# The two expert outputs of a token sorted by target row, and the first of them added ahead of the last expert's writes

**Profile.** How to read it: one execution, slowest core, us unless ns; L and a number is a source line. 1 busy time by engine, 2 the same in 40 slices (tenths; PEclk the granted TensorE clock), 3 DMA queues, 4 the chain that set the end, 5 groups by cost and what they waited for, 6 DMA issues and landing times.

```text
span 521.3 us, 12304 instructions
## 1 busy us (share of the span) xinstructions
PE 331.5 (64%) x3468; PEld 303.8 (58%) x3468; DVE 433.4 (83%) x1323; ACT 313.1 (60%) x713; POOL 300.2 (58%) x285
## 2 busy tenths in 40 slices
PE   1665849485674828230089999999999999900000
PEld 1554839375564827130069999999999999800000
DVE  5688888999998899989359999999999999901997
ACT  3588687878797754129667767767776776500000
POOL 2000057676687777776507787777777777773000
PEclk9878878787979887655579999999999999965555
DMA  7507355861413111113237664654544442113996
GB/s 208 162 5 279 116 188 142 139 171 37 132 42 126 42 41 53 51 51 94 74 62 101 108 99 101 110 96 104 94 89 99 87 97 63 53 41 93 333 345 196
DMA packets 115313, 58.98 MB, mean 113 GB/s; under 512 B 63995, under 2 KB 108960, under 8 KB 115252
## 3 DMA queue, kind: packets, MB, share of 16 engines
q1 hardware_dynamic: 97872, 36.63, 30.2%
q0 software_dynamic: 8640, 16.87, 11.1%
q10 hardware_dynamic: 8740, 4.72, 3.0%
HBM read 25.85 MB, written 23.94 MB: 96 GB/s over the span
## 4 chain that ended last, share of the span: by engine, by line
POOL 33%; issue 20%; PE 19%; DVE 13%; ACT 7%; DMA 2%; DVEq 1%; POOLq 1%; SPq 0%; ACTq 0%
POOL expert_out L387 24%; POOL expert_rows L375 9%; PE bank L616 5%; DVE X L1113 4%; PE bank L607 4%; ACT S L429 4%; PE bank L591 2%; PE bank L598 2%; PE bank L632 2%; DVE S L825 2%; ACT S L436 1%; PE bank L625 1%; DVEq L1113 1%; DVE stats L783 1%; POOLq L387 1%
## 5 line engine op out<-in xcount | busy, mean ns | idle before, releaser
L387 POOL DMA_INDIRECT expert_out<-y_sb,tag x142 | 158.1, 1113 | 60.7 <-issue 42.7
L550 ACT ACTIVATE S<-bank,b1T,inv 128x256 f32<-128x256 f32 x284 | 137.4, 563 | 60.1 <-PE bank L715 60.0
L375 POOL DMA_INDIRECT expert_rows<-pack_even,target_even x64 | 69.3, 1083 | 88.0 <-DVE target_even L912 69.4
L729 PE MATMUL bank<-w2h,adj_sb 128*128 x568 | 100.2, 219 | 1.4 <-DVE hl L1084 1.3
L731 PE MATMUL bank<-w2h,hl 128*128 x568 | 99.8, 219 | 0.0
L730 PE MATMUL bank<-w2l,adj_sb 128*128 x568 | 99.8, 219 | 0.0
L713 PE MATMUL bank<-xT,w1h 128*128 128x256 f16 x284 | 78.3, 276 | 29.9 <-DMA xT<-expert_rows 29.9
L1084 DVE SCALAR_TENSOR_TENSOR hl<-S,scale,adj_sb 128x1024 f16<-128x1024 f32 x71 | 91.2, 1284 | 2.5
L375 POOL DMA_INDIRECT expert_rows<-pack_odd,target_odd x64 | 69.2, 1081 | 25.9 <-issue 20.3
L714 PE MATMUL bank<-xT,w1h 128*128 128x256 f16 x284 | 78.3, 276 | 0.0
L715 PE MATMUL bank<-xT,w1l 128*128 128x256 f16 x284 | 78.2, 275 | 0.0
(11 more groups left out here) (153 smaller groups left out, 657.8 us busy)
## 6 DMA issues: line engine op xcount, KB each, us to landing
adj_sb<-in_adj_dram SPq DMA_DIRECT2D x8, 1024.0 KB
wf<-expert_out SPq DMA_DIRECT2D x32, 256.0 KB, 6.1
X<-in_x_dram SPq DMA_DIRECT2D x8, 512.0 KB
out_dram<-X ACTq DMA_DIRECT2D x16, 256.0 KB, 5.6
expert_out<-y_sb,tag POOLq DMA_INDIRECT x142
wf<-in_L_ffn_W_dram SPq DMA_DIRECT2D x1, 2048.0 KB, 11.8
xT<-expert_rows SPq DMA_TRANSPOSE x71
tag<-expert_rows SPq DMA_DIRECT2D x71, 1.0 KB
```

Source lines behind the costliest of these rows:

```text
L375: pool.indirect_dma_start(rows_d[:, :], bass.IndirectOffsetOnAxis(ap=targets[b % 2][:, c, t:t + 1], axis=0), packs[b % 2][:, c, t, :], Non ...
L387: pool.indirect_dma_start(y_d[:, :], bass.IndirectOffsetOnAxis(ap=tag[:, s % TS, half, :].bitcast(U32), axis=0), y_sb[:, s % YR, half * P: ...
L550: ins = act.activation(hid[:, k, c * T:(c + 1) * T], Z[k][c // 2][:, (c % 2) * T:(c % 2 + 1) * T], ACT.Gelu, bias=b1T[:, bass.ds(e * C + c ...
L729: pe.matmul(y, hh[:, u % 4, at], hi, start=(c == 0), stop=False)
```

**Old kernel.**

- median of 3 runs: 521.5 us
- profiled execution: time, span: 523.02 us, 521.3 us
- VectorE (DVE) busy: 433.4 us, 83%
- TensorE (PE) busy: 331.5 us, 64%
- ScalarE (ACT) busy: 313.1 us, 60%
- GpSimd (POOL) busy: 300.2 us, 58%
- L387 POOL, indirect writes of expert_out: 142 times, 1113 ns
- L1113 DVE, adds to X: 128 times, 347 ns

**Reference program.**

```python
def _L0_ffn_ref(x, Wg, bg, W1, b1, W2, b2):
    TOP_K = 2
    B, L, D = x.shape
    E = W1.shape[0]
    xf = x.reshape(-1, D)
    gate_logits = xf @ Wg + bg
    top_w, top_i = jax.lax.top_k(gate_logits, TOP_K)
    top_w = jax.nn.softmax(top_w, axis=-1)
    w_dense = jnp.sum(jax.nn.one_hot(top_i, E, dtype=xf.dtype) * top_w[..., None], axis=1)
    out = jnp.zeros_like(xf)
    for e in range(E):
        h = jax.nn.gelu(xf @ W1[e] + b1[e], approximate=False)
        out = out + w_dense[:, e:e + 1] * (h @ W2[e] + b2[e])
    return out.reshape(B, L, D)

x = x + _L0_gnn_ref(_layernorm(x, axis=-1), adj, L0_gnn_W, L0_gnn_a)
x = x + _L0_ffn_ref(_layernorm(x, axis=-1), L0_ffn_Wg, L0_ffn_bg, L0_ffn_W1, L0_ffn_b1, L0_ffn_W2, L0_ffn_b2)
```

**Modification.** Of a token's two target rows the smaller now goes to slot 0 and the larger to slot 1, so slot 0 always holds an expert of 0 to 6. `swapped` records where that turns the two choices round, and `w_slot` holds the weights by slot. `early_landed` holds, for each semaphore of the ring, the count at which all tiles of experts 0 to 6 have landed; after that SyncE reads the half of slot 0 in four DMAs. ScalarE copies it in 16 chunks from SBUF to PSUM, and VectorE adds it to `X` from there. The half of slot 1 is read in 16 chunks after all tiles have landed. The rows of `expert_out` are ordered by partition first (`(k p t)`), and the loops of the end are unrolled.

```diff
--- before.py
+++ after.py
@@ -58,7 +58,7 @@
     LAG = 3
     FC = 16
     FT = TT // FC
-    YS = 8
+    YH = 4
     assert D == P and GT == 2 and C == 4
 
     x_v = x.rearrange("b (t p) d -> p (b t) d", p=P)
@@ -67,7 +67,7 @@
     rows_d = nc.dram_tensor("expert_rows", [E * RS + SPARE * T, ROW], F32).ap()
     parts_d = rows_d.bitcast(F16)
     y_d = nc.dram_tensor("expert_out", [2 * TOK, D], F32).ap()
-    y_v = y_d.rearrange("(k t p) d -> p k t d", k=2, p=P)
+    y_v = y_d.rearrange("(k p t) d -> p k t d", k=2, p=P)
 
     with ExitStack() as ctx:
         def sb(name, shape, dt=F32):
@@ -153,6 +153,11 @@
         targets = [sb("target_even", [P, 2, BT], U32), sb("target_odd", [P, 2, BT], U32)]
         gap = sb("gap", [P, TT])
         wts = sb("wts", [P, 2, TT])
+        swapped = sb("swapped", [P, TT])
+        w_slot = sb("w_slot", [P, 2, TT])
+        slot_pad = sb("slot_pad", [P, YR])
+        early = sb("early", [P, YR], I32)
+        early_landed = sb("early_landed", [P, YR], I32)
 
         cnt = sb("cnt", [P, E])
         cnt_i = sb("cnt_i", [P, E], I32)
@@ -174,7 +179,8 @@
         hl = sb("hl", [P, 4, C * T], F16)
         y_sb = sb("y_sb", [P, YR, T])
 
-        yf = wf[:, :].rearrange("p (s c t d) -> p s c t d", s=YS, c=2, t=FT)
+        y_low = wf[:, :].rearrange("p (q n) -> p q n", q=FC)
+        y_high = [w[:, :].bitcast(F32).rearrange("p (t d) -> p t d", d=D) for w in (w1h, w1l, w2h, w2l)]
 
         s_const = sem("s_const")
         s_wl = sem("s_wl")
@@ -234,8 +240,11 @@
         s_y = sem("s_y")
         s_ys = sem("s_ys")
         s_ysc = [sem(f"s_ysc{i}") for i in range(YR)]
-        s_yl = [sem(f"s_yl{i}") for i in range(YS)]
-        s_fin0 = sem("s_fin0")
+        s_early = sem("s_early")
+        s_ylow = [sem(f"s_ylow{i}") for i in range(YH)]
+        s_yhigh = [sem(f"s_yhigh{i}") for i in range(FC)]
+        s_lifted = sem("s_lifted")
+        s_low = sem("s_low")
         s_fin = sem("s_fin")
         s_out = sem("s_out")
         s_vturn = sem("s_vturn")
@@ -333,19 +342,22 @@
                 for s in range(s0, min(s0 + ES, NT)):
                     load(s, rows[s - s0])
 
+            sp.wait_ge(s_early, 1)
+            landed_rows = [sp.value_load(early_landed[0:1, k:k + 1], min_val=16, max_val=16 * TH * (NT // YR + 1))
+                           for k in range(YR)]
+            for k in range(YR):
+                sp.wait_ge(s_ysc[k], landed_rows[k])
+                sp.sem_inc(s_sturn, 1)
+            for q in range(YH):
+                at = slice(q * (TT // YH), (q + 1) * (TT // YH))
+                sp.dma_start(y_low[:, q * (FC // YH):(q + 1) * (FC // YH), :].rearrange("p q (t d) -> p (q t) d", d=D),
+                             y_v[:, 0, at, :]).then_inc(s_ylow[q], 16)
+
             for k in range(YR):
                 sp.wait_ge(s_ysc[k], 16 * TH * len(range(k, NT, YR)))
-
-            def load_y(q, k):
-                for c in range(2):
-                    sp.dma_start(yf[:, k, c, :, :], y_v[:, c, bass.ds(q * FT, FT), :]).then_inc(s_yl[k], 16)
-
-            for k in range(YS):
-                load_y(k, k)
-            with sp.Fori(1, FC // YS) as r:
-                for k in range(YS):
-                    sp.wait_ge(s_fin, r * YS + (k + 1 - YS))
-                    load_y(r * YS + k, k)
+            for q in range(FC):
+                sp.dma_start(y_high[q // 4][:, q % 4 * FT:(q % 4 + 1) * FT, :], y_v[:, 1, q * FT:(q + 1) * FT, :]
+                             ).then_inc(s_yhigh[q], 16)
 
         @block.gpsimd
         def _(pool):
@@ -365,7 +377,9 @@
                       allow_small_or_imprecise_dtypes=True)
             pool.iota(region[:, :, :], pattern=[[0, BT], [RS, E]], base=0, channel_multiplier=0,
                       allow_small_or_imprecise_dtypes=True)
-            pool.iota(y_row[:, :, :], pattern=[[TOK, 2], [P, TT]], base=0, channel_multiplier=1)
+            pool.iota(y_row[:, :, :], pattern=[[TOK, 2], [1, TT]], base=0, channel_multiplier=TT)
+            pool.iota(slot_pad[:, :], pattern=[[-1, YR]], base=YR - 1, channel_multiplier=0,
+                      allow_small_or_imprecise_dtypes=True)
             pool.iota(tau[:, :], pattern=[[1, TAB]], base=0, channel_multiplier=0,
                       allow_small_or_imprecise_dtypes=True).then_inc(s_const, 1)
 
@@ -558,9 +572,16 @@
                     gelu(s, es[s - s0])
 
 
-            with act.Fori(0, FC) as q:
+            act.wait_ge(s_g, 2 * NT)
+            for q in range(FC):
+                if q % (FC // YH) == 0:
+                    act.wait_ge(s_ylow[q // (FC // YH)], 16)
+                if q >= 4:
+                    act.wait_ge(s_low, q - 3)
+                act.activation(bank[1 + q % 4][:, :], y_low[:, q, :], ACT.Copy).then_inc(s_lifted, 1)
+            for q in range(FC):
                 act.wait_ge(s_fin, q + 1)
-                act.dma_start(out_v[:, bass.ds(q * FT, FT), :], X[:, bass.ds(q * FT, FT), :]).then_inc(s_out, 16)
+                act.dma_start(out_v[:, q * FT:(q + 1) * FT, :], X[:, q * FT:(q + 1) * FT, :]).then_inc(s_out, 16)
             act.wait_ge(s_out, 16 * FC)
 
         @block.tensor
@@ -884,6 +905,7 @@
                 choose(oh2, m2, f2, None, 0)
                 dve.tensor_tensor(picks[:, :, :], oh1[:, :, :], oh2[:, :, :], ALU.add).then_inc(s_picks, 1)
                 dve.tensor_tensor(gap[:, bass.ds(l * BT, BT)], m2[:, :], m1[:, :], ALU.subtract)
+                dve.tensor_tensor(swapped[:, bass.ds(l * BT, BT)], f1[:, :], f2[:, :], ALU.is_lt)
 
             def picks_total(l):
                 dve.wait_ge(s_picks, l + 1)
@@ -909,7 +931,8 @@
                 dve.wait_ge(s_phi, l + 1)
                 dve.scalar_tensor_tensor(lo, xn2[:, :, :], X_SCALE, hi, ALU.mult, ALU.subtract)
                 dve.tensor_copy(pack[:, :, :, D].bitcast(U32), y_row[:, :, bass.ds(l * BT, BT)])
-                dve.tensor_copy(target[:, :, :], target_f[:, :, :]).then_inc(s_pack, 1)
+                dve.tensor_tensor(target[:, 0, :], target_f[:, 0, :], target_f[:, 1, :], ALU.min)
+                dve.tensor_tensor(target[:, 1, :], target_f[:, 0, :], target_f[:, 1, :], ALU.max).then_inc(s_pack, 1)
 
             def maximum(n, full, landed):
                 dve.wait_ge(landed, 16)
@@ -1068,6 +1091,14 @@
             lt(dve.tensor_scalar(wts[:, 1, :], gap[:, :], 1.0, None, ALU.add))
             lt(dve.reciprocal(wts[:, 0, :], wts[:, 1, :]))
             lt(dve.tensor_tensor(wts[:, 1, :], gap[:, :], wts[:, 0, :], ALU.mult))
+            lt(dve.tensor_tensor(gap[:, :], wts[:, 1, :], wts[:, 0, :], ALU.subtract))
+            lt(dve.tensor_tensor(swapped[:, :], swapped[:, :], gap[:, :], ALU.mult))
+            dve.tensor_tensor(w_slot[:, 0, :], wts[:, 0, :], swapped[:, :], ALU.add)
+            dve.tensor_tensor(w_slot[:, 1, :], wts[:, 1, :], swapped[:, :], ALU.subtract)
+            lt(dve.tensor_scalar(early[:, :], slot_pad[:, :], cum[:, 3, E - 2:E - 1], None, ALU.add))
+            lt(dve.tensor_scalar(early[:, :], early[:, :], YR.bit_length() - 1, None, ALU.arith_shift_right))
+            dve.tensor_scalar(early_landed[:, :], early[:, :], float(16 * TH), 16.0, ALU.mult, ALU.max
+                              ).then_inc(s_early, 1)
             dve.wait_ge(s_tab, 1)
 
             for n in range(2 * E):
@@ -1103,20 +1134,20 @@
                 outputs(u, es[u])
 
 
-            def finish(q, k, loaded):
-                dve.wait_ge(s_yl[k], loaded)
-                for c, done_ in enumerate((s_fin0, s_fin)):
-                    if c:
-                        dve.wait_ge(s_fin0, q + 1)
-                    for t in range(FT):
-                        xt = X[:, bass.ds(q * FT + t, 1), :].rearrange("p o d -> p (o d)")
-                        last = dve.scalar_tensor_tensor(xt, yf[:, k, c, t, :], wts[:, c, bass.ds(q * FT + t, 1)], xt,
-                                                        ALU.mult, ALU.add)
-                    last.then_inc(done_, 1)
-
-            with dve.Fori(0, FC // YS) as r:
-                for k in range(YS):
-                    finish(r * YS + k, k, r * 32 + 32)
+            def add(q, slot_, y):
+                for t in range(FT):
+                    n = q * FT + t
+                    last = dve.scalar_tensor_tensor(X[:, n, :], y[:, t, :], w_slot[:, slot_, n:n + 1], X[:, n, :],
+                                                    ALU.mult, ALU.add)
+                return last
+
+            for q in range(FC):
+                dve.wait_ge(s_lifted, q + 1)
+                add(q, 0, bank[1 + q % 4][:, :].rearrange("p (t d) -> p t d", d=D)).then_inc(s_low, 1)
+            for q in range(FC):
+                dve.wait_ge(s_low, q + 1)
+                dve.wait_ge(s_yhigh[q], 16)
+                add(q, 1, y_high[q // 4][:, q % 4 * FT:(q % 4 + 1) * FT, :]).then_inc(s_fin, 1)
 
 
 # ---- launch: one core; inputs and output as the reference has them ----
```

**Predicted.** The prediction took VectorE to set the pace of the kernel's end, with the DMA engines coming level after the change. It summed 521.5 - 17.5 + 3.3 = 507, less a little for the reads: 506 us, range 500 to 512.

**Outcome.** Run time went down by 3.4%.

The changed kernel takes 506.0 us, the median of four runs (503.99 to 506.93), against 522.75 us for the kernel before in the same comparison. The ratio is 0.966 (95% interval 0.963 to 0.970), so it is faster by 3.4%: 17.5 us by the ratio, 16.8 us by the two medians. The profiled execution took 503.99 us, the fastest of the four, with a span of 502.3 us.

The account below looks back on a forecast made before the run.

Parts of the forecast that it names:

- the end would shrink by 16 to 18 us: End of the kernel: 64 adds, about 19.5 us in place of 37.7, would be left, saving about 16 to 18 us.
- the adds fit in the gap: VectorE's 22.77 us idle before the last adds: 64 adds take about 20 us, from 458 to 478, just inside.
- 19.5 us of adds: End of the kernel: the 64 adds left for VectorE take about 19.5 us, at 2.34 us for eight.
- 24 us of reads and stores: End of the kernel: 4.2 MB read and 4.2 MB stored take 24 us at 345 GB/s, level with VectorE.
- longer runs of bytes might help: Reads at the end: longer runs of bytes in each read may help, taking a little off 507 us.
- The way to slower: Writes to expert_out 32 KB apart land slowly; 142 GpSimd instructions wait 0.2 us each: about 534 us; chance of slower 0.03.
- The 2.6 us set down for two more small operations: Sorting in each of eight batches, where VectorE is busiest: a comparison and another operation, 0.16 us each, cost 2.6 us.
- The handful of operations behind the tile table: Operations after the tile table: they fall where VectorE waits anyway, so no cost was set down.
- The 0.8 us forecast for slower writes: GpSimd's writes while VectorE works: some 1.35 us instead of 1.29 an instruction, 14 times, costing 0.8 us.
- 3.3 us of costs: Total given back across the kernel: 2.6 us for sorting and 0.8 us for slower GpSimd writes, entered as 3.3 us.
- 521.5: Time in us of the kernel before, from which the prediction's sum started.

**Why the prediction was right, and which of its steps were not.**

**The main cause.** The kernel went from 522.75 to 506.0 us because VectorE, which sat idle at the end of the expert stage while GpSimd still wrote the last tiles (22.8 us before, 6.5 now), does 64 of its 128 last adds in that time, those of slot 0 (the smaller target row of each token). With everything else of the change kept and only the early read held back until all tiles have landed, the kernel took 521.8 us; with it, 506.0. So 15.8 of some 17 us are this overlap. The prediction said so, and that the end would shrink by 16 to 18 us; from the start of GpSimd's last write to the end of the span it went from 46.7 to 29.3 us, 17.4 less.

**Whether the adds fit in the gap.** It was forecast that they run from 458 to 478 us. They ran from 462.8 to 479.3. The start was missed by 4.8 us: 64 of the 71 tiles belong to experts 0 to 6, so their last write is only number 128 of 142, at 454.94, and the first read needs 4.95 us more. The pace made up for it: 64 adds in 16.6 us in place of some 20, 0.26 us an add in place of the 0.29 taken over from the old end, since VectorE's waits for its own last add, one in eight adds, are gone. The data of slot 1 came at about the time the adds of slot 0 ended, as its reads start at 475.2 us and the first four land after 3.6 us by the median; so the late start cost next to nothing. That the two errors cancel is luck.

**What sets the new end.** The prediction held VectorE (19.5 us of adds; they took 16.9) and the DMA engines (24 us of reads and stores) to be about level. It is the DMA engines: with 32 of the last 64 adds left out the kernel still took 507.0 us, with VectorE done 10.8 us ahead of the end. The 24 us, from 8.4 MB at 345 GB/s, were the right size, as from the last landing at about 475 to the end it is 27 us, with the delay of the first read and the last store in them. Reads and stores share one limit, though SyncE issues the ones and ScalarE the others, 355 GB/s together from 480 to 490. The Trainium skill, Trainium Kernel Development and Optimization, section Key Constraints, says that DMAs issued from different engines all run on the same 16 DMA engines and interleave; this trace agrees, as both kinds ran together at 355 GB/s and not at twice the 344 of stores alone.

**The reads.** That longer runs of bytes might help held while slot 0 is read (420 GB/s, GpSimd's writes included, against 345 with the rows of `expert_out` in the order of before), but hardly for the time: with that old order the kernel took 507.3 us, with the new one 506.0, and the intervals of the two overlap. The way to slower, that writes 32 KB apart land so late that GpSimd has to wait, did not occur: 142 writes at 1113 ns, with 61 us of idle time ahead of them in all, before and after, and the last that the end waits for landed 2.1 us after its issue in both.

**The cost of sorting.** The 2.6 us set down for two more small operations in each of eight batches were most likely too much. The kernel before with the sorting alone took 524.3 against 523.6 us, a ratio of 1.002 (0.9997 to 1.005), or 1.2 us by the ratio, with 2.6 us at the very end of the interval; and in the traces the first and the last target rows are 161.6 us apart with it and 161.4 without, and GpSimd's first write to `expert_out` starts at 274.5 us in both. That VectorE is the busiest engine of a stage did not put each of its operations on the path. The handful of operations behind the tile table, for which nothing was set down, cost 0.5 us at most: from the first target rows to GpSimd's first write to `expert_out` it is 205.1 us in the changed kernel and 204.6 before.

**GpSimd beside VectorE.** The 0.8 us forecast for slower writes did not come: 0.98 us each, 1.29 us apart, also while VectorE added from PSUM. But the prediction set nothing down for the source of the adds, neither as a cost nor as a way to slower, and of all that was tried there lay the largest risk of the change. With the adds straight from SBUF, one write of GpSimd took 15.71 us, until 0.85 us after the last of the 64 adds, and the kernel took 521.9 us: nearly the whole gain was lost. With a wait for its own last add in front of each chunk of four, still from SBUF, which costs VectorE 0.145 us each time, it took 507.8 us, and no write beside the adds took over 1.14 us. So ScalarE's copies to PSUM hardly speed up the adds (16.63 us for 64 against 16.89); they keep GpSimd writing. The trace of the kernel before held a sign of it: a write of GpSimd that started 0.16 us into an instruction of VectorE with both inputs in SBUF (`hl`, 1.28 us) took 1.99 us and ended 0.87 us after it.

The Trainium skill, SBUF — State Buffer, section Who interferes with whom, has a port pair that VectorE and GpSimd share under an exclusive lock, and says that a VectorE instruction with two inputs in SBUF contends with a GpSimd instruction that reads SBUF, while one with at most one input in SBUF, outside some faster modes, does not. The traces agree on who collides with whom: 0.98 us for each write beside the adds from PSUM, 1.99 and 15.71 us beside instructions with both inputs in SBUF. By that section the lock is held for one instruction, which fits the 1.99 us; an add is 0.35 us here, and the measured stall of 15.71 us spans some 55 adds that followed each other without a gap. Why GpSimd did not get in between two of these adds, while the write just before it did and took 1.01 us, stays open.

The sum came out at 506 us with small errors that cancel, and the exact hit is luck: 3.3 us of costs were forecast and at most about 1.2 measured, but the kernel before took 522.75 us in this comparison where the sum began with 521.5.

**What to carry to other kernels.**

When an engine waits at the end of a stage for the last writes of another, ask which part of its input is already final, and order the data so that this part can be named (here by the smaller expert); what that can be worth is the idle time, less the wait until the part has landed and been read. Before VectorE is put to work beside GpSimd's indirect DMAs, look where its operands lie: one input in PSUM, or a short wait every four instructions, kept GpSimd going here, and a row of instructions with both inputs in SBUF and no gap stopped it almost for its whole length. Look in the trace that is at hand for writes that take longer beside such an instruction. Once the work has moved, ask what the new limit is; here it is bytes through the DMA engines, so faster adds at the end would bring nothing.

**What the runs showed of the hardware that was not expected.**

- A single indirect DMA instruction of GpSimd took 15.71 us instead of 0.98 while VectorE ran 64 adds of 128 x 128 with both inputs in SBUF back to back; with a pause that costs 0.145 us after every fourth add the longest took 1.14 us. The instruction ahead of it, started 0.7 us after the first add, still took only 1.01 us. Why that one got through was not tried.
- One instruction of this kind is enough to hold a write up: in the kernel before, 60 of the 68 writes that started while VectorE ran an instruction of 1.28 us with both inputs in SBUF ended 0.85 to 0.87 us after that instruction's end, and took 1.02 to 1.99 us.
- An add of 128 x 128 takes almost the same time from PSUM and from SBUF: 345 and 347 ns by the median, 0.26 us from one to the next.
- Reads in runs of 8 KB, with GpSimd's writes beside them, came to 420 GB/s, and in runs of 512 bytes to 345.
